# Two orders swapped in the last attention, and a bank of its own for the second sequence's turned probabilities

### Which function is being tuned?

```python
b, n, _ = x.shape
m = latents.shape[1]
xn = layernorm(x, ln_x_g, ln_x_b)
ln = layernorm(latents, ln_l_g, ln_l_b)
q = ln @ Wq.T
kv = jnp.concatenate([xn @ Wkv.T, ln @ Wlkv.T], axis=1)
k, v = (kv[..., :INNER], kv[..., INNER:])
split_heads = lambda t: t.reshape(t.shape[0], t.shape[1], HEADS, DIM_HEAD).transpose(0, 2, 1, 3)
q, k, v = (split_heads(q), split_heads(k), split_heads(v))
qn = rmsnorm(q, qn_g) * SCALE
kn = rmsnorm(k, kn_g)
attn = jnp.einsum('bhid,bhjd->bhij', qn, kn)
full_mask = jnp.pad(mask, ((0, 0), (0, m)), constant_values=True)
attn = jnp.where(full_mask[:, None, None, :], attn, -jnp.finfo(attn.dtype).max)
attn = jax.nn.softmax(attn, axis=-1)
out = jnp.einsum('bhij,bhjd->bhid', attn, v)
out = out.transpose(0, 2, 1, 3).reshape(b, m, INNER)
return out @ Wo.T + bo
```

### Which lines change?

ScalarE's exponentials move behind the copies of q and k and behind the squares. VectorE's sum of squares moves ahead of the reciprocal and the division. The second sequence's turned probabilities go to bank 3, which also takes the turned q and k; TensorE gets one wait more for that, and its wait ahead of each turning is for one copy fewer.

```diff
+        def pt_bank(i):
+
+            return bank[(6, 3)[i]]
+
...
-                at_least(pe, s.pt_sb, 2 * m + i)
+                at_least(pe, s.pt_sb, 2 * m - 1 + i)
                 for h in range(2):
                     pr = sc3[:, u, i, h, :]
-                    pe.transpose(bank[6][0:S2, h * P:(h + 1) * P], pr[:, 0:S2], ident[:, :])
-                    ins = pe.transpose(bank[6][:, (2 + h) * P:(3 + h) * P], pr[:, S2:KL], ident[:, :])
+                    pe.transpose(pt_bank(i)[0:S2, h * P:(h + 1) * P], pr[:, 0:S2], ident[:, :])
+                    ins = pe.transpose(pt_bank(i)[:, (2 + h) * P:(3 + h) * P], pr[:, S2:KL], ident[:, :])
...
                     pe.wait_ge(s.qk, n)
                     at_least(pe, s.kt_sb, n - 1)
+                    at_least(pe, s.pt_sb, 2 * (n - 2))
...
             def step(n, q):
                 u = q % 2
-                if within(n, 2, N3 + 2):
-                    act.wait_ge(s.shift, n - 1)
-                    at_least(act, s.pt_ps, 2 * (n - 3))
-                    for i in range(g3):
-                        for h in range(2):
-                            k = 2 * i + h
-                            ins = nc.scalar.activation(sc3[:, u, i, h, :], bank[4 + h][:, i * KL:(i + 1) * KL], ACT.Exp,
-                                                       bias=neg3[:, k:k + 1], scale=HD ** -0.5,
-                                                       accum_out=tot[:, k:k + 1])
-                    ins.then_inc(s.ex, 1)
                 if within(n, 1, N3 + 1):
                     act.wait_ge(s.qkt_ps, n)
...
                     ins.then_inc(s.sq, 1)
+                if within(n, 2, N3 + 2):
+                    act.wait_ge(s.shift, n - 1)
...
+                    ins.then_inc(s.ex, 1)
+                if within(n, 0, N3):
                     at_least(act, s.o_ps, n - 3)
...
-                        nc.scalar.copy(pT3[0:S2, 4 * i * P:(4 * i + 2) * P], bank[6][0:S2, 0:2 * P])
-                        nc.scalar.copy(pT3[:, (4 * i + 2) * P:(4 * i + 4) * P], bank[6][:, 2 * P:4 * P])\
+                        nc.scalar.copy(pT3[0:S2, 4 * i * P:(4 * i + 2) * P], pt_bank(i)[0:S2, 0:2 * P])
+                        nc.scalar.copy(pT3[:, (4 * i + 2) * P:(4 * i + 4) * P], pt_bank(i)[:, 2 * P:4 * P])\
...
             def step(n, u):
+                if within(n, 0, N3):
+                    dve.wait_ge(s.sq, n + 1)
+                    dve.reduce_sum(ss[:, :], sq[:, :].rearrange("p (h d) -> p h d", d=HD), AX.X).then_inc(s.ss, 1)
+                    dve.wait_ge(s.ss, n + 1)
+                    dve.tensor_scalar(sr[:, :], ss[:, :], 1.0 / HD, RMS_EPS ** 2, ALU.mult, ALU.max).then_inc(s.sr, 1)
                 if within(n, 2, N3 + 2):
                     e = sc3[:, u, :, :, :].rearrange("p t h j -> p (t h) j")
                     dve.wait_ge(s.ex, n - 1)
...
-                if within(n, 0, N3):
-                    dve.wait_ge(s.sq, n + 1)
-                    dve.reduce_sum(ss[:, :], sq[:, :].rearrange("p (h d) -> p h d", d=HD), AX.X).then_inc(s.ss, 1)
-                    dve.wait_ge(s.ss, n + 1)
-                    dve.tensor_scalar(sr[:, :], ss[:, :], 1.0 / HD, RMS_EPS ** 2, ALU.mult, ALU.max).then_inc(s.sr, 1)
```

More of the change, by code:

```diff
@@ L1158, in step @@
                     ins.then_inc(s.sq, 1)
+                if within(n, 2, N3 + 2):
+                    act.wait_ge(s.shift, n - 1)
+                    at_least(act, s.pt_ps, 2 * (n - 3))
+                    for i in range(g3):
+                        for h in range(2):
+                            k = 2 * i + h
+                            ins = nc.scalar.activation(sc3[:, u, i, h, :], bank[4 + h][:, i * KL:(i + 1) * KL], ACT.Exp,
+                                                       bias=neg3[:, k:k + 1], scale=HD ** -0.5,
+                                                       accum_out=tot[:, k:k + 1])
+                    ins.then_inc(s.ex, 1)
+                if within(n, 0, N3):
                     at_least(act, s.o_ps, n - 3)
```

### Where does the old version spend its time?

One profiled execution on the slowest core, in us unless ns is written; L12 is line 12 of the kernel. 1 busy time (PEld: TensorE's weight loads), 2 busy tenths in 40 slices (PEclk: granted clock), 3 DMA queues, 4 the chain that ended last, 5 costly groups with the idle time before them and its releaser, 6 DMA issues.

```text
span 1609.1 us, 26695 instructions
## 1 busy us (share of the span) xinstructions
PE 1296.7 (81%) x7807; PEld 1033.0 (64%) x7808; DVE 868.6 (54%) x2396; ACT 700.6 (44%) x1677; POOL 408.4 (25%) x577
## 2 busy tenths in 40 slices
PE   7999952629997999999996899887319994787488
PEld 6999851416776999999986566555206662565346
DVE  4888765310103777777776376657402323776543
ACT  4666621214443666666662234343103332666331
POOL 1111025770003333333312000022250004665200
PEclk9999956558998999999996599977559996999679
DMA  8200010122321000000004000000021110000001
GB/s 204 86 0 0 0 40 26 40 102 83 108 85 30 14 12 11 13 13 11 11 4 164 0 9 7 3 1 24 11 90 53 41 41 23 16 15 7 1 14 39
DMA packets 56611, 58.56 MB, mean 36 GB/s; under 512 B 12673, under 2 KB 46513, under 8 KB 55409
## 3 DMA queue, kind: packets, MB, share of 16 engines
q1 hardware_dynamic: 50411, 45.26, 9.3%
q0 software_dynamic: 6144, 12.60, 2.7%
HBM read 35.98 MB, written 21.86 MB: 36 GB/s over the span
## 4 chain that ended last, share of the span: by engine, by line
PE 65%; DVE 12%; POOL 8%; issue 6%; ACT 4%; DMA 2%; DVEq 1%; POOLq 1%; SPq 0%; ACTq 0%
PE banks L375 13%; PE banks L483 7%; PE banks L498 6%; POOL slots_x L1674 5%; PE banks L1495 5%; PE banks L1956 4%; PE banks L1838 4%; PE banks L1848 4%; PE banks L1503 4%; PE banks L524 3%; PE banks L510 3%; PE banks L1974 2%; PE banks L1352 2%; ACT sb_raw L1141 1%; DVE sb_X L2087 1%
## 5 line engine op out<-in xcount | busy, mean ns | idle before, releaser
L375 PE MATMUL banks<-sb_ctxT,sb_fold 96*128 (+1 forms) x1536 | 250.3, 299 | 9.6 <-POOLq L285 9.0
L375 PEld LDWEIGHTS banks<-sb_ctxT,sb_fold 96*128 96x128 f32 x1536 | 217.0, 194 | 10.7 <-POOLq L285 9.2
L483 PE MATMUL banks<-sb_work 128*128 128x128 f32 x960 | 136.0, 278 | 2.0 <-issue 1.8
L317 POOL TENSOR_TENSOR sb_ve<-sb_mv,sb_epss 128x1 f32<-128x1 f32 (+1 forms) x104 | 20.6, 198 | 453.3 <-DVE sb_mv L312 453.3
L579 ACT COPY sb_work<-banks 128x256 f32<-128x256 f32 (+1 forms) x160 | 78.2, 489 | 106.2 <-PE banks L510 103.5
L483 PEld LDWEIGHTS banks<-sb_work 128*128 128x128 f32 x960 | 119.9, 191 | 4.8 <-issue 2.1
L1503 PEld LDWEIGHTS banks<-sb_w,sb_hid 128*128 128x128 f32 x704 | 88.7, 192 | 40.3 <-issue 26.3
L1674 POOL DMA_INDIRECT slots_x<-sb_xall,sb_raw x96 | 93.2, 970 | 82.5 <-DVE sb_raw L1753 29.4
L1495 PE MATMUL banks<-sb_xall,sb_w 128*128 (+1 forms) x224 | 111.5, 617 | 2.1 <-DVE sb_X L2060 1.2
L2087 DVE SCALAR_TENSOR_TENSOR sb_X<-banks,sb_gates,sb_X 128x128 f32 (+1 forms) x256 | 82.4, 349 | 43.7 <-PE banks L1503 29.2
L674 DVE TENSOR_REDUCE sb_top<-banks 128x6 f32<-128x462 f32 (+1 forms) x160 | 85.7, 535 | 35.1 <-PE banks L498 35.0
(11 more groups left out here) (247 smaller groups left out, 2701.6 us busy)
## 6 DMA issues: line engine op xcount, KB each, us to landing
slots_x<-sb_w SPq DMA_DIRECT2D x4, 1024.0 KB, 13.5
sb_w<-in_L_w SPq DMA_DIRECT2D x16, 256.0 KB, 3.1
sb_score<-slots_x SPq DMA_DIRECT2D x16, 256.0 KB, 2.7
slots_y<-sb_silu SPq DMA_DIRECT2D x16, 256.0 KB, 2.3
sb_raw<-in_L_w SPq DMA_DIRECT2D x1, 4096.0 KB, 14.2
sb_score<-slots_x SPq DMA_DIRECT2D x39, 64.0 KB, 1.8
slots_y<-sb_silu SPq DMA_DIRECT2D x39, 64.0 KB, 1.5
sb_fold<-in_L_w SPq DMA_DIRECT2D x1, 2048.0 KB, 19.0
```

What stands on the lines that cost most here:

```text
L375: ins = pe.matmul(dst[:, 2 * i * S2:2 * (i + 1) * S2], fold_w[:, (h + i) * P:(h + i + 1) * P], ctxT[:, ds(first_seq * S2, 2 * S2)], start= ...
L483: ins = pe.matmul(bank[7][:, 0:D], probsT[:, i * P:(i + 1) * P], vals[:, i * P:(i + 1) * P], start=(i == 0), stop=(i == a.wide // P - 1))
```

### How long did it take before?

| what | value |
|---|---|
| median of 3 runs | 1608.29 us (1608.22 to 1612.48) |
| the profiled execution | 1611.05 us, its span 1609.1 us |
| TensorE busy, whole span | 1296.7 us (81%) |
| VectorE / ScalarE / GpSimd busy, whole span | 54% / 44% / 25% |
| the last attention's first and last exponential start | 1369.4 us, 1504.6 us |
| 1459 to 1468 us: TensorE, VectorE, ScalarE, GpSimd busy | 6.69, 6.60, 5.94, 6.12 us |
| 1459 to 1468 us: granted TensorE clock | 1.00 |
| 9 us stretches with granted clock 0.81, of 15 from 1369 to 1504 us | 5 |

### What happened to the run time?

New time over old: 1.0177, so slower.

The changed kernel takes 1638.94 us (median of 4 runs, 1636.85 to 1640.58), the kernel before on the same chip 1610.38 us (1608.22 to 1612.5). The ratio is 1.0177, with a 95% interval of 1.0154 to 1.0199: slower by some 28.6 us. The profiled execution took 1638.27 us and its span is 1636.4 us.

A forecast was written before the change was run, and what follows sets the result against it. It took a ring of waits between ScalarE and VectorE to set the pace, 9.03 us a round; 7.5 us for a new ring through TensorE plus some 3 us for slower stretches, 10 us in sum, gave 1618 us, between 1611 and 1623.

The forecast's parts named there:

- a ring between ScalarE and VectorE: Last attention, before: exponentials, copies, squares, sum, scaling, mask, maximum and exponentials again set the pace, 9.03 us a round.
- The new ring: Last attention: first turning, value products, turned q and k, q/k/v matmuls, squares, exponentials, next turning; 9.57 us against 9.03.
- The bank of its own: Second sequence's turned probabilities in the last attention: saves perhaps 0.15 us of 4.02 us, leaving 3.87.
- TensorE's slower stretches: Last attention: no longer vanish in TensorE's idle time; 1.35 us each for two or three rounds, some 3 us.
- the ring's term: Last attention: 0.54 us more a round in the 14 steps with both squares and exponentials, 7.5 us.
- It would end on the other side: Last attention, TensorE at q/k/v matmuls about 1 us sooner: VectorE sets about 8.7 us, time about 1604 us.

### Why the prediction got the direction right and the size wrong

The kernel became slower by 1.77% (1638.94 against 1610.38 us). The main cause is ScalarE's order in the last attention: with its exponentials moved behind the squares and nothing else changed the kernel took 1644.91 us. That order costs in two ways. At full TensorE clock it makes rounds of 9.55 to 9.63 us out of some 8.95; and it lengthens TensorE's wait for the divided probabilities from 1.65 to some 3.2 us, after which the granted clock is lower in 12 of 15 rounds, not in 5, just where TensorE has come onto the path. With 20 transposes that nothing needs in that gap the changed kernel ran at a granted clock of 1.00 and took 1618.63 us, 20.3 us less; the same transposes in the kernel before took it to 1607.59 us, only 3 to 4 us less. So of the 28.6 us the order costs 11.0 at full clock (1618.63 - 1607.59), and some 17.5 are what the lower clock costs more than it did before.

- Before, a ring between ScalarE and VectorE sets the pace and TensorE has slack: right. With TensorE kept at the full clock by the 20 transposes the kernel before went only from 1611.64 to 1607.59 us (ratio 0.9979), and turning the probabilities 0.4 us later, as the transposes made it, lengthened no round.
- The exponentials now stand behind squares that need the q, k, v matmuls, which stand behind the value products, which need the previous exponentials: right, and the trace of after shows the ring closed, each step starting when the one before ends, 9.56 us from one first turning to the next where 9.57 was forecast.
- The new ring costs 0.54 us a round in 14 rounds, 7.5 us: this term was somewhat undersized. With both orders at full clock it is 9.2 us in the rounds of the profiled executions and 11.0 us in the medians. The new round was right at 9.56 us, though many take 9.63; the old one was taken from a single round of 9.03 us, while the first 14 intervals average 125.13 / 14 = 8.94 us.
- The bank of its own saves perhaps 0.15 us of the 4.02 us from the first turning to TensorE free again: the size came out, 3.82 us in a full-clock round, but not by the bank. With ScalarE's order alone and the shared bank the same way takes 3.81 us, so here the right number is luck. With the bank alone the kernel took 1608.77 us, ratio 0.9987.
- TensorE's slower stretches cost 1.35 us each in two or three rounds, some 3 us: this is the step that failed. The clock cost some 17.5 us more than before, not 3, and that is most of the miss; the ring's term makes the other 3.5 us. It took the pattern of the clock from the old profile, five slow rounds of fifteen of which two or three would count, as if it were given. But the change lengthens TensorE's own gap, and with it come more stretches at the lower clock. Twelve of fifteen rounds held one, and they lost some 1.7 us each: the changed kernel's rounds sum to 161.72 us, with the 20 transposes in the gap to 141.25, 20.5 us less. In the round that starts at 1464.71 us, 1.35 us were lost up to the end of the scores (2.94 us, not 1.55) and 0.32 in the second sequence's transposes behind them. The forecast range, 1611 to 1623 us, rested on the same assumption and left no room for it. With the clock kept up the changed kernel took 1618.63 us; that this is nearly the forecast 1618 is chance, as that sum held 3 us for the clock and too little for the ring.
- It would end on the other side if TensorE reached the q, k, v matmuls about 1 us sooner: it didn't; they started 4.31 us after the first turning, where 3.87 + 0.50 = 4.37 was reckoned.

That the idle gap brings the low clock, and not the order by some other way, is shown twice, each time by work put in the gap with the order left alone. The changed kernel went from 1638.94 to 1618.63 us. With the exponentials between the copies and the squares the full-clock round is 8.93 us, hardly longer than before, yet the kernel took 1631.5 us; the same kernel with transposes in the gap took 1610.8 us, 3.2 us over the kernel before with the same transposes. The rows of the changed kernel fit: behind one gap of 3.21 us the first transpose already ran at the lower clock (0.49 us, not 0.33), and behind one of 3.20 us it fell by the time of the scores.

The Trainium skill's page "TensorE: Matmul & The Clock Gate" says in Part 1, under "What's actually happening", that "the default state is throttled, and activity releases the throttle". The trace agrees: the granted clock went from 0.82 and 0.85 to 1.00 when work that nothing needs was put in the gap.

The section "HAM oscillation — how this bites in real kernels" of the same page of the Trainium skill tells of a kernel in which every wait for data let the clock fall, so that each tile started slow. The rounds of 11 us and more behind gaps of 3.2 us are a like case, with a wait for another engine in the place of a transfer, though here three rounds of fifteen kept a granted clock of 1.00.

### What carries over to other kernels?

When an order is changed so that one engine's work of this step goes ahead of another's, follow the new wait all the way round: if it closes a ring through an engine that had slack, sum the ring, and ask how long that engine now stands idle in it. For TensorE the idle time is a cost in itself: a longer gap can lower the clock of just the work that follows it, so the share of slow stretches must not be carried over from the profile before. To price the clock by itself, fill the gap with harmless transposes and look at the granted clock and the time together; here two such kernels, one in each order, told 20 us of clock from 11 us of order.

### What did the runs show of the hardware?

- An order whose round at full clock is hardly longer than before's (8.93 to 9.17 us against some 8.94) was slower by 1.3%, nearly all of it by the clock: 1631.5 us without and 1610.8 us with 20 transposes in each gap of some 2.6 us. With the same transposes the order of before took 1607.59 us.
- Not each such gap is followed by the lower clock: the round from 1486.93 us had a gap of 3.13 us ahead of it and stayed at 1.00, the one from 1464.71 us had 3.20 us and did not stay there. What decides between them no run here shows.
- Short gaps do it too, if less often: in the kernel before five rounds of fifteen held the lower clock, such as the one behind a gap of 1.73 us at 1435.16 us, whose scores took 2.90 us. With the 20 transposes in the gap none did.
- The extra transposes cost nothing that can be measured where TensorE had slack: 20 of them take 2.35 us, more than the 1.65 us of the gap in the kernel before, and no kernel that had them was slower than the same kernel without.
- The table load ahead of the first exponential (1.28 us) began at 1365.2 us before and had ended well ahead of the first exponential at 1369.4 us. In the changed kernel it stands behind the squares, at 1369.8 us, and the first exponential starts as it ends, at 1371.1 us: from the stage's first turning of the input to the first exponential it is 20.3 us after and 18.0 us before. What the load alone costs was not tried.
